# Differential attention with adaptive norm: the last attention segment and the last output job by halves of 256 queries

### What does this kernel compute?

```python
h = _layernorm(x) * (1 + ca) + sa
q, k, v = h @ Wq.T, h @ Wk.T, h @ Wv.T          # 32 heads of 8 for q and k, 16 heads of 16 for v
attn_w = softmax((q * hd ** -0.5) @ k.T)
aw = attn_w[:, :, 0] - lam * attn_w[:, :, 1]
attn = aw @ v
attn = attn * rsqrt(mean(attn * attn, -1) + 1e-05) * subln_w * (1.0 - LAMBDA_INIT)
x = x + ga * (attn @ Wo.T)
h = _layernorm(x) * (1 + cb) + sb
x = x + gb * (h @ (w_ternary * scale).T)
```

### Which lines change?

The last segment goes through its keys twice, once for each half of its queries: a score tile holds both pairs and 256 queries, the first eight units close the sum of half 0 in `pv`, the last eight that of half 1 in `aux`. VectorE takes over no tile there. Head sums and norm are done for each half on its own, those of half 0 at units 11 and 13. The last two in-segment steps of the job before last stand at units 0 to 3 and 5 to 8, and its sixth step goes to `pv` behind the segment. The last output job runs by halves of two token blocks, in banks 0 to 3 for its products and 4 and 5 for its transposes, which ScalarE evacuates; VectorE adds the residuals, from `e_x` to `a_x` and back. The output goes out in three stores.

```diff
@@ -120,6 +120,9 @@
     LATE = LAST - 1
     E_LATE = [[2 * NG // 2 + 2 + 8 * tc + d for d in (0, 1, 3, 4, 5, 6)] for tc in range(NC - 1)]
 
+
+    E_LAST = {4 * SEGS - 2: close(BODY - NB), 4 * SEGS - 1: close(BODY - NB + 5)}
+
     def norm_at(body):
 
         return (3 * NB + 14 if body < GP - 1 else BODY - 4)
@@ -150,10 +153,11 @@
         else:
             for tc, places in enumerate(E_LATE):
                 for i, p in enumerate(places):
-                    if LATE + p // (2 * SEGS) == body:
-                        for q, u in enumerate(part(p % (2 * SEGS))):
-                            assert u not in at, (body, tc, i, u)
-                            at[u] = ("e", b * NC + tc, i, q)
+                    if p >= 4 * SEGS - 2:
+                        if body == LAST and p in E_LAST:
+                            put("e", b * NC + tc, [()] * i + [E_LAST[p]])
+                    elif LATE + p // (2 * SEGS) == body:
+                        put("e", b * NC + tc, [()] * i + [part(p % (2 * SEGS))])
         if turn:
             for i, u in enumerate(M_TURN):
                 assert u not in at, (body, "m", i, u)
@@ -172,7 +176,7 @@
 
         b, gp, seg = k // (GP * SEGS), k // SEGS % GP, k % SEGS
         turn = gp == GP - 1 and b < B - 1
-        if k % (GP * SEGS) == 0 or (turn and seg >= 3):
+        if k % (GP * SEGS) == 0 or k == ALL_SEGS - 1 or (turn and seg >= 3):
             return 0
 
         light = {("a", 0): 1, ("a", 1): 1, ("a", 6): 2, ("a", 7): 2, ("e", 0): 2, ("e", 2): 1, ("e", 3): 1, ("e", 4): 2, ("e", 5): 2}
@@ -233,8 +237,12 @@
         return unit // NB * NB + sums_of(unit // NB).index(unit % NB) + 1
 
 
-    TAIL_E = [(NC - 2, E_STEPS - 1)] + [(NC - 1, i) for i in range(E_STEPS)]
     LAST_JOB = (B - 1) * NC
+    FINAL = B * NC - 1
+
+    LAST_BANKS = (2, 3, 0, 1)
+    LAST_TURN = 4
+    Q = CH // 2
 
     SPLITS = {1: (0,), 2: (1, 2), 3: (3,)}
     M_LINKS = 2 + 4 + M_BOUNDS + 1 + P_LINKS
@@ -387,8 +395,12 @@
         def group_of(body, s):
             return (min(body, LATE) % GP) * 2 + place_of(body, s)[0]
 
-        def tail_bank(tc, i):
-            return aux if tc < NC - 1 else (pv, aux)[i % 2]
+        def halved(body, u):
+
+            return body * BODY + u >= (ALL_SEGS - 1) * NB
+
+        def half_bank(h):
+            return (pv, aux)[h][:, h * Q:(h + 1) * Q]
 
         def probs_of(unit, pair):
 
@@ -487,6 +499,11 @@
         seg_rs_done = sem("seg_rs_done")
         seg_done = sem("seg_done")
         seg_stored = sem("seg_stored")
+        last_product = sem("last_product")
+        last_evacuated = sem("last_evacuated")
+        last_turned = sem("last_turned")
+        last_turned_read = sem("last_turned_read")
+        last_stored = sem("last_stored")
         d_read = sem("d_read")
         d_chain = sem("d_chain")
         d_done = sem("d_done")
@@ -740,9 +757,18 @@
                 if b < B - 1:
                     sp.wait_ge(seg_stored, (b + 1) * (GP * SEGS * DMA))
 
-            for tc in (NC - 2, NC - 1):
-                e_store(B - 1, tc, (LAST_JOB + tc + 1) * E_STEPS)
-            sp.wait_ge(e_stored, (B * NC + 1) * DMA)
+            e_store(B - 1, NC - 2, FINAL * E_STEPS)
+
+            def last_store(first, n, evacuated):
+                sp.wait_ge(last_evacuated, evacuated)
+                t = (NC - 1) * CH + first * P
+                sp.dma_start(out[B - 1:B, t:t + n * P, :].rearrange("o (n p) e -> p (o n) e", p=P), e_x[:, first:first + n, :]).then_inc(last_stored, DMA)
+
+            last_store(0, 2, 3)
+            last_store(2, 1, 4)
+            last_store(3, 1, 5)
+            sp.wait_ge(e_stored, B * NC * DMA)
+            sp.wait_ge(last_stored, 3 * DMA)
 
 
         @block.gpsimd
@@ -849,9 +875,17 @@
                         pool.wait_ge(m_evacuated, B * M_STEPS)
                         for tile in keys[2:]:
                             nc.gpsimd.memset(tile.rearrange("p s t -> p (s t)").bitcast(F32), ONE_PAIR).then_inc(late_cleared, 1)
+                    if body * SEGS + s == ALL_SEGS - 1:
+                        break
                     pool.wait_ge(seg_ms_done, body * SEGS + s + 1)
                     nc.gpsimd.tensor_tensor(seg_rs[:, :], seg_ms[:, :], neg_half[0:64, :], ALU.pow).then_inc(seg_rs_done, 1)
-            e_power(LAST_JOB + NC - 1)
+            for h in range(2):
+                pool.wait_ge(seg_ms_done, ALL_SEGS + h)
+                c = slice(h * (Q // 32), (h + 1) * (Q // 32))
+                nc.gpsimd.tensor_tensor(seg_rs[:, c], seg_ms[:, c], neg_half[0:64, c], ALU.pow).then_inc(seg_rs_done, 1)
+            for h in range(2):
+                pool.wait_ge(e_var, FINAL + 1 + h)
+                nc.gpsimd.tensor_tensor(e_rstd[:, 2 * h:2 * h + 2], e_ve[:, 2 * h:2 * h + 2], neg_half[:, 0:2], ALU.pow).then_inc(e_rstd_done, 1)
 
 
         @block.scalar
@@ -935,6 +969,11 @@
                         if ring >= PRING:
                             act.wait_ge(pv_done, PRING + summed(RING[ring - PRING]))
                     nc.scalar.activation(exps_of(body * (2 * BODY) + n), slots[slot_of(body, n)], ACT.Exp).then_inc(exp_done, 1)
+            for h in range(2):
+                for c in range(EC):
+                    act.wait_ge(last_turned, h * EC + c + 1)
+                    nc.scalar.activation(e_hT[:, c, h * Q:(h + 1) * Q], ps[:, LAST_TURN + c, h * Q:(h + 1) * Q], ACT.Identity,
+                                         bias=cols_sb[:, 2, c, B - 1:B], scale=cols_sb[:, 3, c, B - 1:B]).then_inc(last_turned_read, 1)
 
 
         @block.tensor
@@ -987,22 +1026,6 @@
                 if i < 4:
                     return transposed(normed, i - 2, p, bank)
                 return token_product(e_hT, wf_gated, (i - 4) * 2 + p // 2, p % 2, bank)
-
-            def e_whole(job, i):
-
-                if (job - LAST_JOB, i) == TAIL_E[0]:
-                    pe.wait_ge(e_evacuated, job * E_STEPS + i)
-                elif i == 0:
-                    pe.wait_ge(e_loaded, (job + 1) * 3 * DMA)
-
-                    pe.wait_ge(seg_done, ALL_SEGS)
-                else:
-                    pe.wait_ge(e_evacuated, job * E_STEPS + i - (0 if i == 4 else 1))
-                if i == 2:
-                    pe.wait_ge(e_normed, job + 1)
-                for p in range(PIECES):
-                    last = e_piece(i, p, tail_bank(job - LAST_JOB, i))
-                last.then_inc(e_product, 1)
 
             def m_transposes(k, bank):
                 for n in range(BPC):
@@ -1037,6 +1060,15 @@
                     pe.wait_ge(d_read, shares_below(before) + 1)
                 else:
                     pe.wait_ge(exp_done, SLOTS + exps_below(before + 1))
+                if halved(body, u):
+                    h, blk = n % (PAIRS * NB) // NB, n % NB
+                    for pair in range(PAIRS):
+                        for half in range(2):
+                            at = 64 * half
+                            last = nc.tensor.matmul(slots[slot_of(body, n)][:, half, pair * Q:(pair + 1) * Q], keys[buf][at:at + KS_ROWS, pair, blk * P:(blk + 1) * P],
+                                                    queries[buf][at:at + KS_ROWS, pair, tc * CH + h * Q:tc * CH + (h + 1) * Q], start=True, stop=True)
+                    last.then_inc(scores_ready, 1)
+                    return
                 for half in range(2):
                     at = 64 * half
                     last = nc.tensor.matmul(slots[slot_of(body, n)][:, half, :], keys[buf][at:at + KS_ROWS, n % PAIRS, blk * P:(blk + 1) * P],
@@ -1051,6 +1083,20 @@
                     pe.wait_ge(pv_read, body * SEGS + seg + 1)
                 unit = body * BODY + u
                 pe.wait_ge(exp_done, SLOTS + exps_below(PAIRS * (unit + 1)))
+                if halved(body, u):
+                    h = blk // (NB // 2)
+                    if blk == NB // 2:
+
+                        pe.wait_ge(e_evacuated, FINAL * E_STEPS - 1)
+                    for j in range(PAIRS):
+                        key = (PAIRS * blk + j) % NB
+                        for pair in range(PAIRS):
+                            for half in range(2):
+                                row = 32 * (2 * pair + half)
+                                last = nc.tensor.matmul(half_bank(h)[row:row + VW, :], values[buf][:, key, half, :], probs_of(unit, j)[:, half, pair * Q:(pair + 1) * Q],
+                                                        start=(key == 0), stop=(key == NB - 1))
+                    last.then_inc(pv_done, 1)
+                    return
                 if shared_unit(unit):
                     pe.wait_ge(d_done, SHARES[unit // NB + 1])
                 blks, sums = [blk] * PAIRS, sums_of(unit // NB)
@@ -1221,11 +1267,47 @@
                             last = e_piece(i, p, aux)
                             if p == PIECES - 1:
                                 last.then_inc(e_product, 1)
-            for u in body_sums(LAST)[BODY - LAG:]:
+            def last_products(hT, w, h, c):
```

(126 more changed lines are left out.)

### What did one profiled run look like?

One profiled execution on the slowest core, in us unless ns is written; L12 is line 12 of the kernel. 1 busy time (PEld: TensorE's weight loads), 2 busy tenths in 40 slices (PEclk: granted clock), 3 DMA queues, 4 the chain that ended last, 5 costly groups with the idle time before them and its releaser, 6 DMA issues.

```text
span 3760.2 us, 76079 instructions
## 1 busy us (share of the span) xinstructions
PE 3631.0 (97%) x32110; PEld 920.0 (24%) x32110; DVE 2324.3 (62%) x3626; ACT 3674.5 (98%) x4033; POOL 622.4 (17%) x402
## 2 busy tenths in 40 slices
PE   7999999999999999999999999999999999999997
PEld 5222222122222222222222222222222222212222
DVE  7477686773266666566336666766534575687675
ACT  4999999999999999999999999999999999999996
POOL 5211202111121211212112121121201101101101
PEclk8999999999999999999999999999999999999998
DMA  8211121112211222121221311222114110200000
GB/s 262 61 46 40 39 50 42 37 41 62 46 44 44 63 52 43 48 53 56 46 58 40 72 37 43 52 67 44 49 36 89 43 44 15 52 18 14 20 21 24
DMA packets 133741, 189.27 MB, mean 50 GB/s; under 512 B 11424, under 2 KB 108496, under 8 KB 133384
## 3 DMA queue, kind: packets, MB, share of 16 engines
q1 hardware_dynamic: 132568, 183.44, 19.8%
q10 hardware_dynamic: 816, 0.79, 0.1%
HBM read 98.59 MB, written 85.40 MB: 49 GB/s over the span
## 4 chain that ended last, share of the span: by engine, by line
ACT 53%; PE 32%; issue 13%; SPq 1%; DVE 1%; POOL 0%; DMA 0%; POOLq 0%; DVEq 0%; ACTq 0%
ACT probs L937 52%; PE ps L1064 17%; PE ps L1042 10%; PE ps L964 2%; ACT wmod_sb L937 2%; PE ps L972 1%; PE ps L958 1%; DVE seg_t L1410 1%; SPq L515 0%; PE ps L1022 0%; DMA wmod_sb<-in_wmod_dram 0%; SPq L565 0%; POOL a_parts L818 0%; PE ps L1009 0%; PE ps L947 0%
## 5 line engine op out<-in xcount | busy, mean ns | idle before, releaser
L937 ACT ACTIVATE probs<-ps 128x1024 f32<-128x1024 f32 x3878 | 3572.0, 1158 | 8.9 <-PE ps L1042 7.3
L1064 PE MATMUL ps<-probs,values 128*32 128x512 f32 x14552 | 1931.3, 605 | 7.0 <-DVE seg_t L1410 3.9
L1042 PE MATMUL ps<-queries,keys 51*128 51x512 bf16 x7680 | 1266.2, 384 | 79.5 <-ACT probs L937 23.9
L853 POOL TENSOR_TENSOR seg_rs<-seg_ms,neg_half 64x16 f32<-64x16 f32 x128 | 370.2, 2892 | 2419.0 <-DVE seg_ms L1419 2419.0
L1042 PEld LDWEIGHTS ps<-queries,keys 51*128 51x128 bf16 x7680 | 311.5, 93 | 1524.9 <-ACT probs L937 1340.7
L1410 DVE STREAM_TRANSPOSE seg_t<-ps 128x512 f32<-128x512 f32 x128 | 91.7, 717 | 664.3 <-PE ps L1064 664.3
L1064 PEld LDWEIGHTS ps<-probs,values 128*32 128x32 f32 x14552 | 290.1, 108 | 595.9 <-issue 486.8
L1379 DVE TENSOR_SCALAR d_y<-ps 128x1024 f32<-128x1024 f32 x109 | 133.5, 1224 | 154.2 <-PE ps L1042 154.2
L1398 DVE SCALAR_TENSOR_TENSOR wmod_sb<-wmod_sb,d_y 128x1024 f32<-128x1024 f32 x151 | 184.9, 1225 | 5.2
L1399 DVE SCALAR_TENSOR_TENSOR wmod_sb<-wmod_sb,gates 128x1024 f32<-128x1024 f32 x151 | 184.9, 1225 | 5.2
L1397 DVE SCALAR_TENSOR_TENSOR wmod_sb<-wmod_sb 128x1024 f32<-128x1024 f32 x151 | 184.7, 1223 | 4.4
(11 more groups left out here) (168 smaller groups left out, 1997.3 us busy)
## 6 DMA issues: line engine op xcount, KB each, us to landing
queries<-q_scr SPq DMA_DIRECT2D x58, 384.0 KB
keys<-k_scr SPq DMA_DIRECT2D x58, 384.0 KB
v_scr<-a_v SPq DMA_DIRECT2D x16, 1024.0 KB, 4.5
values<-v_scr SPq DMA_DIRECT2D x29, 512.0 KB
k_scr<-a_parts SPq DMA_DIRECT2D x28, 384.0 KB, 2.6
q_scr<-a_parts SPq DMA_DIRECT2D x28, 384.0 KB, 2.6
e_x<-in_x_dram SPq DMA_DIRECT2D x18, 512.0 KB, 5.9
out_dram<-e_y SPq DMA_DIRECT2D x16, 512.0 KB, 3.0
```

Source lines behind the costliest of these rows:

```text
L853: nc.gpsimd.tensor_tensor(seg_rs[:, :], seg_ms[:, :], neg_half[0:64, :], ALU.pow).then_inc(seg_rs_done, 1)
L937: nc.scalar.activation(exps_of(body * (2 * BODY) + n), slots[slot_of(body, n)], ACT.Exp).then_inc(exp_done, 1)
L1042: last = nc.tensor.matmul(slots[slot_of(body, n)][:, half, :], keys[buf][at:at + KS_ROWS, n % PAIRS, blk * P:(blk + 1) * P], queries[buf][ ...
L1064: last = nc.tensor.matmul(pv[j:j + VW, :], values[buf][:, blks[pair], half, :], probs_of(unit, pair)[:, half, :], start=(blk == sums[0]), ...
```

### What were the times without the change?

| what | value |
| --- | --- |
| median of 3 runs | 3761.69 us (3758.47 to 3761.99) |
| the profiled execution's own time | 3761.92 us |
| its span | 3760.2 us |
| PE busy | 3631.0 us (97%) |
| ScalarE (ACT) busy | 3674.5 us (98%) |
| VectorE (DVE) busy | 2324.3 us (62%) |
| GpSimd (POOL) busy | 622.4 us (17%) |
| chain of waits by engine | ACT 53%; PE 32%; issue 13% |

### Faster or slower?

The kernel needs nearly the same time, 0.42% less.

The changed kernel takes 3743.38 us (median of 5, 3743.29 to 3744.85) against 3759.83 us (median of 5, 3758.02 to 3761.99): 16.45 us faster by the medians. The ratio of the runs is 0.9958, 95% interval 0.9946 to 0.9969, or 11.7 to 20.3 us.

The account below looks back on a forecast made before the run. It took a serial tail of 33.5 us behind back-to-back exponentials on ScalarE as the bound. Tail pieces of 17.3 us plus 2 gave 19.2, a gain of 14.3 less 1.8, or 12.5: 3749.2 us, range 3745.5 to 3753.5.

Parts of the forecast that it names:

- the tail is the place where the change acts: Behind the last value product: one serial chain of 33.5 us, of which only half 1 stays serial in the new tail.
- Its sum for the new tail without any allowance: From the last value product to the span's end: the pieces by halves make 17.3 us.
- The head chain: In the tail, on VectorE ahead of the power: falls from 3.5 to about 2.2 us by halves.
- the attention product's rest: In the tail: only half 1's second chunk is still needed, about 0.85 us instead of 4.94.
- residual to normed rows: In the tail: evacuation, statistics, power and normalising take about 4.2 us, with half 0's work in between.
- transposes and product together: In the tail: transposes 1.9 us instead of 3.68, feed-forward product 1.7 instead of 6.00, as PE keeps a higher clock.
- the last additions: In the tail, ahead of the store: the last evacuation takes 0.4 us.
- The store: At the end of the tail: the last store takes 3.4 us, as before.
- The 2 us added for hand-overs and a clock that drops in some gaps: In the tail: an allowance of 2 us on top of 17.3, giving 19.2 us.
- The one exponential more in the last segment: In the last segment: ScalarE takes back the block VectorE had taken over, costing 0.92 us.
- 0.9 us more for PE: In the last segment: two moved output-job steps and twice the weight loads of 256-column score products cost an estimated 0.9 us.
- the forecast's way to a slower kernel: Exposed weight loads, some 0.6 us for each of 16 units, and PE at 1.2 GHz in the tail: 3763 us; slower 0.02.

### Why the time fell, and why by more than was forecast

The change made the kernel 16.45 us faster, because the tail behind the last value product fell from 33.5 to 16.2 us, less 0.8 us that the last segment became longer. Two causes of the tail's 17.3 us were told apart, and within the first the part of the last store. The tails are each from one traced execution, so tenths of a microsecond in these shares are not certain.

1. **Less work one behind the other: 12.1 us.** With useless products in PE's gaps, so that the granted clock stayed at 1.00, the old tail was still 28.3 us; the changed kernel's, also at 1.00, is 16.2. With only the segment halved the tail was 26.5 us, of which 1.2 are transposes at a lowered clock (3.19 against 1.99): 25.3, so 3.0 us for this part. With only the output job halved and PE kept busy it was 24.7, of which 1.6 are a slowed product: 23.1, so 5.2 us. The other 3.9 us came only with both together: half 0's attention product, residual and statistics can run under half 1's head chain only if half 0's heads are ready early and its job can go on alone. The two corrections for the clock are worked out from durations at either level, not from a run. The same correction of the kernel with only the job halved and nothing in PE's gaps (a tail of 25.7 us, with the attention product at 6.54 in place of 3.66) gives 22.8 us, in line with the 23.1. That these 3.9 us are the overlap is read from the changed kernel's timeline, where half 0's attention product, residual addition and statistics run from 3726.64 to 3731.04, beside half 1's head chain and power; no run took the overlap alone away.
2. **The clock: 5.2 us between the traces.** The old kernel's PE stood idle for 6.6 us ahead of the attention product and 5.5 us ahead of the transposes; the transposes then ran at a granted clock of 0.50 and took 3.68 us, and the last product took 6.00. In the old kernel with only PE's gaps filled they took 1.99 and 3.71, the attention product's 4.94 us is an estimated 3.66 at full clock, and the tail fell by 5.2 us: the three differences, 1.69, 2.29 and 1.28, are this sum. It is what the clock cost in that one execution, one of the longer ones (3761.92 us, where two later sets of runs had medians of 3758.09 and 3760.51). In a trace of the old kernel with only VectorE's tile taken out, whose tail is the same work, other pieces met the low clock, and by the same durations it cost an estimated 4.4 us. In whole executions, filling the gaps gave 1.9 us by the medians and 3.0 by the ratio, with an interval from -6.8 to +0.8. So the clock's share of the median gain stays open; it is not the main part, because the old kernel with its gaps filled, at 3756.2 us, is still 12.8 us above the changed kernel's 3743.38 (two sets of runs). The changed kernel's longest wait of PE in the tail is 1.1 us and the clock was 1.00 in every window. The Trainium skill, "TensorE: Matmul & The Clock Gate", Part 1, says that the gate has only two ratios, half and full, and that it follows how busy the array has been. The traces agree: 0.50 over the whole of the old transposes, 1.00 with the gaps filled, and values between where a window spans a change.
3. **A smaller last store: 1.2 us, within the 12.1, and there within the part that the job by halves has alone.** The last transfer is 128 KB instead of 512 KB. With one 512 KB store put back alone the time from the last addition to the end was 3.5 us, not 2.2, and the tail 17.4, not 16.2.

The forecast, step by step:

- That the tail is the place where the change acts, and that it falls because only half 1 stays serial: right.
- Its sum for the new tail without any allowance, 17.3 us: 1.1 us above the measured 16.2, which is the store, while the other terms' misses nearly cancel. The head chain took 2.5 us (2.2 forecast), the power 1.63 (1.65), the norm 1.1 (1.0), the attention product's rest 1.1 (0.85), residual to normed rows 3.6 (4.2), transposes and product together 3.0 (3.6), the last additions 0.86 (0.4). The store is the term that was mis-sized: 2.2 us instead of 3.4. The forecast carried the old 512 KB transfer over although the diff splits it in three. The Trainium skill, "DMA: Bandwidth & Descriptors", "Anatomy of one DMA", gives about 2.0 us fixed plus the bytes over 436 GB/s, a fit for transfers that GpSimd issues; by it 128 KB are an estimated 2.3 us and 512 KB 3.2. The traces agree with it for SyncE's: 2.2 and 3.4.
- The 2 us added for hand-overs and a clock that drops in some gaps: the step that failed most. Nothing of them was measured: without the store the terms add up to 13.9 us, the time from the last value product to the end of the last addition was 14.0 with all hand-overs in it, and the granted clock was 1.00 in every window of the tail. The tail was forecast at 19.2 us and measured at 16.2 (17.3 and 2 are 19.3; the forecast wrote 19.2). The allowance is about 2.0 of these 3.0 us, and the store is the rest.
- The one exponential more in the last segment, 0.92 us: right, and a little less in size. From one VectorE read of a segment's sum to the next the segment grew by 0.8 us (25.49 to 26.27), and by 0.8 in the old kernel with only VectorE's tile taken out (26.32).
- 0.9 us more for PE, from twice the weight loads and the moved steps: wrong. The segment grew by nothing beyond the exponential. For one unit, eight score products of 256 columns take 0.54 us in the chain of waits, what four of 512 took, and sixteen records of value products 1.00 us against 0.99 for eight. The additional weight loads show no time of their own, so the forecast's way to a slower kernel, 256-column products that expose their weight loads, did not occur either.

These misses all lie on one side: 3.0 us in the tail and 0.9 in the segment are the 3.9 us between 12.5 and 16.4. The forecast of 3749.2 us lies 5.8 above the measured median, and the other 1.9 us are no miss of the mechanism: it started from the median of three runs of the old kernel, 3761.69, and over five runs that median was 3759.83.

### What carries over to other kernels?

Where a serial tail goes from engine to engine, halving only its producer or only its consumer gave 3.0 and 5.2 us here at full clock, both together 12.1: look for the second half whose chain can hide the first half's job, and leave it banks of its own so that neither waits for the other. Price such a tail by the chain with each piece at full clock. Instead of a flat allowance for a low clock, price it piece by piece, from rows at either level, and only behind the gaps that the new chain will have. And read the last store by its own size, since nothing runs behind it.

### What did the hardware show beyond that?

- The time of GpSimd's power on small tiles grew in a straight line with the elements of one partition: 2.89 us for 64x16, 1.63 for 64x8, 1.01 for 128x4, 0.70 for 128x2, by an estimate from these four 0.16 us an element and 0.4 us for the start.
- A gap's length alone did not tell where the clock fell: with the job halved and the first gap filled, PE paused 1.46 and then 1.90 us and a product soon after took 3.51 us for 32 records in place of 1.93 (granted 0.54), while with only the segment halved the attention product stood at full speed (64 records in 3.66 us, granted 1.00) behind a wait of 3.73 us. The changed kernel with waits of at most 1.1 us kept 1.00.
- Filling PE's gaps with useless products was worth 5.2 us of the old tail in the trace. In whole executions it was 1.9 us by the medians and 3.0 by the ratio, with an interval that reaches zero: one trace shows where such a gain comes from, but not how much of it a typical execution has.
